# Wider cond products, two more warm-up matmuls and a load on another queue in a gated FFN

**Profile.** How to read it: one execution, slowest core, us unless ns; L and a number is a source line. 1 busy time by engine, 2 the same in 40 slices (tenths; PEclk the granted TensorE clock), 3 DMA queues, 4 the chain that set the end, 5 groups by cost and what they waited for, 6 DMA issues and landing times.

```text
span 214.7 us, 4160 instructions
## 1 busy us (share of the span) xinstructions
PE 210.9 (98%) x1069; PEld 173.3 (81%) x1069; DVE 178.4 (83%) x392; ACT 143.4 (67%) x204; POOL 24.0 (11%) x122
## 2 busy tenths in 40 slices
PE   8999999999999999999999999999999999999994
PEld 4888888788788888888888888888888888888884
DVE  2489989999898948989599777979779895998884
ACT  4269798998657966369575694667753696745631
POOL 1000221001300050001400023000410005000000
PEclk9999999999999999999999999999999999999999
DMA  5992002876478532964439624695229653254565
GB/s 152 334 416 87 5 0 76 275 166 124 98 257 183 150 87 61 259 156 126 97 98 236 151 104 97 225 202 151 67 41 280 157 147 86 72 86 129 176 108 179
DMA packets 75069, 31.69 MB, mean 148 GB/s; under 512 B 64560, under 2 KB 65712, under 8 KB 74928
## 3 DMA queue, kind: packets, MB, share of 16 engines
q1 hardware_dynamic: 74480, 30.88, 53.5%
q10 hardware_dynamic: 576, 0.66, 0.9%
HBM read 19.47 MB, written 12.06 MB: 147 GB/s over the span
## 4 chain that ended last, share of the span: by engine, by line
PE 98%; DVE 0%; POOL 0%; issue 0%; POOLq 0%
PE gate_ps L486 34%; PE val_ps L486 34%; PE y_ps L513 7%; PE gate_ps L431 3%; PE y_ps L431 3%; PE val_ps L431 3%; PE spare_ps L513 2%; PE setup_ps L513 2%; PE setup_ps L486 2%; PE setup_ps L431 2%; PE y_ps L418 1%; PE spare_ps L486 1%; PE spare_ps L431 1%; PE val_ps L599 0%; PE val_ps L584 0%; PE spare_ps L423 0%
## 5 line engine op out<-in xcount | busy, mean ns | idle before, releaser
L617 ACT ACTIVATE gelu<-gate_ps,rs 128x512 f32<-128x512 f32 x58 | 38.8, 675 | 32.9 <-PE gate_ps L486 29.6
L819 DVE TENSOR_TENSOR h<-val_ps,gelu 128x512 f32<-128x512 f32 x57 | 38.7, 680 | 18.0 <-PE val_ps L486 13.1
L626 ACT ACTIVATE h_round<-h,round_bias,quant 128x1024 f32<-128x1024 f32 x28 | 34.9, 1246 | 20.3 <-DVE quant L872 20.2
L486 PE MATMUL val_ps<-up_hi,xs_hi 128*128 128x512 f32 (+1 forms) x108 | 42.7, 395 | 0.0
L486 PE MATMUL gate_ps<-up_hi,xs_hi 128*128 128x512 f32 x108 | 42.0, 389 | 0.0
L486 PE MATMUL gate_ps<-up_lo,xs_hi 128*128 128x512 f32 x108 | 42.0, 389 | 0.0
L486 PE MATMUL gate_ps<-up_hi,xs_lo 128*128 128x512 f32 x108 | 42.0, 389 | 0.0
L486 PE MATMUL val_ps<-up_hi,xs_lo 128*128 128x512 f32 (+1 forms) x108 | 41.9, 388 | 0.0
L486 PE MATMUL val_ps<-up_lo,xs_hi 128*128 128x512 f32 (+1 forms) x108 | 41.9, 388 | 0.0
L636 ACT ACTIVATE h_int<-h_round 128x1024 bf16<-128x1024 f32 x30 | 40.9, 1364 | 0.9
L886 DVE STREAM_TRANSPOSE h_blocks<-h_int 128x512 int32<-128x512 int32 x30 | 33.4, 1112 | 1.3 <-ACT h_int L636 0.9
(11 more groups left out here) (148 smaller groups left out, 253.7 us busy)
## 6 DMA issues: line engine op xcount, KB each, us to landing
block_rows<-h_blocks SPq DMA_DIRECT2D x30, 256.0 KB, 2.1
h_q<-block_rows SPq DMA_DIRECT2D x120, 64.0 KB, 2.6
x_sb<-x_rows SPq DMA_DIRECT2D x8, 512.0 KB, 3.8
xt_sb<-x_cols SPq DMA_DIRECT2D x7, 512.0 KB, 4.6
y_rows<-x_sb SPq DMA_DIRECT2D x14, 256.0 KB, 2.3
up_sb<-up_t SPq DMA_DIRECT2D x3, 512.0 KB, 9.1
down_sb<-down_t SPq DMA_DIRECT2D x1, 1024.0 KB, 11.4
y_rows<-x_sb SPq DMA_DIRECT2D x4, 128.0 KB, 1.8
```

What stands on the lines that cost most here:

```text
L486: mm = nc.tensor.matmul(out[:, 0:columns.stop - columns.start], x_part, up_part[:, n, k, columns], start=(m == 0), stop=(m == len(every) - 1))
L617: nc.scalar.activation(gelu[:, gelu_slot(i, j, c), :], pair(i, j, c)[0][:, :], ACT.Gelu, scale=rs[:, j:j + 1]).then_inc(gelu_ready, 1)
L626: nc.scalar.activation(h_round[:, slot, :], h_of(i, j)[:, 0:FF], ACT.Identity, scale=quant[:, j:j + 1], bias=bias[:, :])\
L819: nc.vector.tensor_tensor(rows[:, columns], pair(i, j, c)[1][:, :], gelu[:, gelu_slot(i, j, c), :], ALU.mult)\
```

**Old kernel.**

- time before: 216.17 us, median of 3 runs (215.06 to 216.48)
- profiled execution: 216.51 us, span 214.7 us
- PE (TensorE matmul) busy: 210.9 us, 98%
- PEld (weight load) busy: 173.3 us, 81%
- DVE (VectorE) busy: 178.4 us, 83%
- ACT (ScalarE) busy: 143.4 us, 67%
- POOL (GpSimd) busy: 24.0 us, 11%
- chain that ended last: PE 98%

**Task.**

```python
scale = cond @ norm_w.T + 1.0
ms = jnp.mean(x * x, axis=-1, keepdims=True)
h = x * (scale[:, None, :] * jax.lax.rsqrt(ms + EPS))
u = h @ up_w.T
val, gate = jnp.split(u, 2, axis=-1)
h = val * jax.nn.gelu(gate, approximate=False)
hq = act_quant(h)               # per row, to -128..127 and back
wq = weight_quant(down_w)       # to -1, 0, 1 and back
y = hq @ wq.T
return y + x
```

**Change tried.** The matmul of scale_product takes 128 columns of the cond_norm tile as its moving operand instead of 16; the first 16 are cond, the others the first 112 columns of norm_w, whose results nobody reads. The one-row matmul that starts the same accumulation is widened to match. Two more warm-up matmuls of 128 columns stand in front of scale_product(0). The load of the second part of cond_norm is issued by ScalarE, between the second and the third piece of the first up weights, instead of by SyncE.

```diff
-WARM_LONG, WARM_SHORT, WARM_LAST = 5, 1, 2
+WARM_LONG, WARM_SHORT, WARM_LAST = 5, 3, 2
...
             sp.dma_start(xt_sb[:, 0, 0, TOK:body_tokens], x_cols[0, :, 0, TOK:body_tokens]).then_inc(xt_first_loaded[1], 16)
-            sp.dma_start(cond_norm_sb[:, COND_FIRST[1]], cond_norm_t[:, COND_FIRST[1]]).then_inc(cond_loaded[1], 16)
             sp.dma_start(xt_sb[:, 0, 1, :], x_cols[0, :, 1, :]).then_inc(xt_loaded, 16)
...
                 pe.wait_ge(cond_loaded[k], 16)
-                nc.tensor.matmul(scale_ps[k][:, 0:batches], norm_sb[:, k, :], cond_norm_sb[:, 0:batches],
+                nc.tensor.matmul(scale_ps[k][:, 0:P], norm_sb[:, k, :], cond_norm_sb[:, 0:P],
                                  start=False, stop=True).then_inc(scale_ps_ready, 1)
...
             for k in range(K):
-                nc.tensor.matmul(scale_ps[k][:, 0:batches], unit[:, :], unit[:, 0:batches], start=True, stop=False)
+                nc.tensor.matmul(scale_ps[k][:, 0:P], unit[:, :], unit[:, :], start=True, stop=False)
...
             for n, (k, columns) in enumerate(FIRST_PIECES):
+                if k == 1:
+                    act.dma_start(cond_norm_sb[:, COND_FIRST[1]], cond_norm_t[:, COND_FIRST[1]])\
+                        .then_inc(cond_loaded[1], 16)
                 act.dma_start(up_sb[:, 0, k, columns], up_t[:, 0, k, columns]).then_inc(up_first_loaded[n], 16)
```

**After the run.** About level: a run takes 0.4% more time than it did.

The changed kernel takes 216.81 us (median of 22, 216.37 to 217.4), the kernel before, in the same rounds, 216.02 us (median of 22, 214.78 to 217.62). The ratio is 1.004 with a 95% interval of 1.0025 to 1.0056: 0.8 us slower, and outside the range that was predicted. The times lie closer together than those of the kernel before.

The account below looks back on a forecast made before the run. TensorE was taken as the bound; an earlier clock rise, limited by data, was to gain 1.0 us: 216.2 - 1.0 = 215.2 us, with 0.2 us named for xt. Forecast 215.3 us, range 214.7 to 216.6 us.

Parts of the forecast that it names:

- What bounds the kernel: Whole span: TensorE, busy for 98%, is the bound; a shift of its first products reaches the end nearly whole.
- The moved load: Opening, ScalarE's queue: first up_hi about 0.45 us later, half of it hidden; earlier issue of xt gains 0.2 us.
- The start: Before the first gate product: warm-ups fill a wait, cond products pay 0.1 to 0.3 us each; gate about 0.3 us later.
- The clock: TensorE's opening: filled thin stretches may bring 2.4 GHz some 3 us sooner, before 7 us; first val product gains 1.0 us.
- After an early rise the data set the pace: Second k: products wait for xs_hi until 8.85 us, last xs_lo ends at 11.48 us; first val product near 12.2 us.
- The sum: Whole time: 216.2 - 1.0 = 215.2 us, with 0.2 us more named for xt and the early delay absorbed in the data wait.

**Why the prediction was wrong.**

The main cause is the moved load. With the cond load alone on ScalarE's queue the kernel took 218.08 us against 215.49 us, a ratio of 1.0107 (1.0067 to 1.0146); with the wider products and the two warm-ups alone it took 215.48 us, 0.9995 (0.9975 to 1.0015). The whole change gives 1.004 (1.0025 to 1.0056): the matmul parts gain nothing by themselves, and with the load moved they go with a smaller loss. What the moved load does is delay the third piece of the first up weights, the 256 KB for the second block k of channels: TensorE's products with it wait until ScalarE has converted it (up_hi), which started at 10.07 us after the change and at 7.41 and 7.96 us in two executions of the kernel before.

- **What bounds the kernel: right.** The prediction said that TensorE bounds it and that a shift of its first products reaches the end. In eight profiles the first val product starts anywhere from 11.99 to 14.05 us, and from there to the end it is always 201.2 to 201.5 us. The times are 203.0 to 203.3 us above that start, so the medians of 216.02 and 216.81 us stand, by an estimate from this, for a first val product near 12.9 us before and 13.7 us after.

- **The moved load: the step that failed.** The prediction gave it two effects, a first up_hi that is later by 0.45 us (it came 0.71 us later, at 4.74 instead of 4.03 us) and a gain of 0.2 us, because the x columns are issued sooner. It put no price on the third piece of up weights, which is issued behind it on ScalarE's queue. That piece was issued at 2.71 us, as the cond load took the place at 2.15 us, and landed 7.34 us later, against 5.2 us before; its conversion started at 10.07 us instead of 7.41 us, and TensorE could not do k = 1 of the first two tiles ahead of it. The x columns, which the prediction took to set the pace, did land sooner, 4.0 us after their issue at 2.00 us (before: 6.2 us after 2.54 us), but that gained nothing. The cond load too came later, at 8.34 us, and held TensorE for 1.08 us. In all four profiles with the cond load in front of the third piece the first val product starts 3.6 us behind that conversion (3.59 to 3.63 us), wherever the clock rose. With the cond load issued behind the third piece, that piece's conversion started at 8.45 us; with SyncE's other loads held back to their old time, at 9.39 us; with the load on SyncE's queue and the matmul parts alone, at 8.02 us. So of the 2.05 us between 8.02 and 10.07 us most, 1.4 to 1.6 us, stems from the cond load standing in front together with the later issue that this brings. The other 0.4 to 0.7 us would be SyncE's larger loads starting sooner, but two executions of one kernel differ by 0.44 and 0.55 us in this start, so that share is not shown.

- **Why the queues collide.** From 4 to 7 us ScalarE's queue sent 192 packets after the change and 195 before, but 0.18 MB instead of 0.30 MB, while SyncE's sent 247 and 249, with 0.64 MB instead of 0.45 MB. The number of packets stayed shared about as before, and the queue with the small ones lost bytes. With the cond load issued behind the third piece, and SyncE's loads as early as after the change, ScalarE's queue moved 0.31 MB again in 211 packets, beside 0.54 MB in 216. With the cond load in front and SyncE's loads held back it moved 0.24 MB in 207. So the cond load's place in the queue takes bytes from the piece behind it, with SyncE's loads early or late; whether SyncE's earlier loads took the rest rests on one profile each. The Trainium skill, "DMA: Bandwidth & Descriptors", section "Queues, rings and completion order", says that SyncE and ScalarE each own one ring on the same 16 DMA engines, and that an engine takes turns between the queues it has work for, a whole packet at a time. Counts as near to each other as 211 and 216, or 192 and 247, in the same 3 us fit with that, but they don't show the turns themselves: the page's packet can hold several rows of a load, while the cond load of 64 rows adds 80 packets to ScalarE's queue here (656 against 576), so that a packet of the profile is no group of rows.

- **The start: the right kind of cost, mis-sized.** The prediction let the two warm-ups hide in a wait for cond and put the first gate product 0.3 us later; it came 0.53 us later (5.28 instead of 4.75 us), and 0.44 us later with the matmul parts alone. The wait of 0.59 us that it relied on was that of the weight load; TensorE itself was busy with warm-ups until 3.63 us, so the cond product moved to 3.94 us. The widened one-row products, which the prediction gave no term, are part of it: the warm-ups start behind them at 1.38 instead of 1.21 us. The pair of cond products then held TensorE 0.73 us instead of 0.54 us.

- **The clock: right on the changed kernel, wrong on the baseline.** The prediction put a gain of 1.0 us on it, and the matmul parts alone gained 0.0 us in the median. It expected the rise to 2.4 GHz before 7 us, and it came near 4.7 us. But it took the rise near 10.1 us, seen in one execution of 216.51 us, for that of the kernel before. A second profile of the unchanged kernel, of 215.22 us, rose near 7.6 us, and started its first val product at 12.20 us; the matmul parts alone, with a rise near 4.7 us, started it at 11.99 us in 215.15 us. Of the 1.3 us between the two profiles that were compared, 1.1 us are thus to be had by the unchanged kernel. Nor does an order of work fix the rise: with SyncE's loads held back TensorE did the same work up to 4.67 us as after the whole change, and rose near 7.7 us. The Trainium skill, "TensorE: Matmul & The Clock Gate", section "The HAM clock gate (the "warmup" mystery)", says that the monitor behind the gate runs freely and doesn't start anew with a kernel, so that the moment of the rise varies; in these two pairs of profiles it does vary, 10.1 against 7.6 us and 4.7 against 7.7 us, though no run shows by what.

- **After an early rise the data set the pace: right.** The prediction said that the products, once at 2.4 GHz, would wait for the x columns of the second k. The matmul parts alone rose 2.9 us sooner than the second profile of the unchanged kernel (4.7 against 7.6 us), yet their first val product came only 0.21 us sooner. Part of the lead was spent on a first gate product 0.41 us later (5.19 against 4.78 us), and part on data: the x columns of the second k were used at 8.34 and 8.52 us, and with the matmul parts alone the product at 10.50 us starts as ScalarE's conversion of the last x columns ends (9.94 + 0.51 us).

- **The sum.** It doesn't add up as written: from 13.30 to 12.2 us there are 1.1 us, the prediction calls them 1.0 us, names 0.2 us more for the x columns and leaves that out of 216.2 - 1.0. Added up with both it would be 214.9 us, farther off still; what decides the miss is the third piece, put at nothing, and the 1.0 us for the clock.

What stays open: the load alone cost 2.6 us in the median, but its two profiled executions took 217.09 and 216.74 us, so what makes its slower ones, up to 218.61 us, was not seen; the granted clock of those reads 1.00. Nor is it shown by which mechanism the matmul parts reduce that loss to the 0.8 us of the whole change. An earlier rise is only argued: in the profiles of the load alone the rise came at 8.6 and 9.3 us and cost nothing behind the third piece, so it could help only in executions that rise later than these.

**What to carry to other kernels.**

Before a small load is put on another queue, look at what is issued behind it there: in this opening 32 KB in front of a 256 KB piece, with the other queue's loads moved forward, delayed the piece's use by 2 us. Where a kernel's times spread by more than the expected gain, as here from 214.8 to 217.6 us in the rounds of the result, one profile is one draw; look at a second one, or at the fastest, before crediting a change with the difference. And an idle time in front of a weight load need not be idle time of TensorE's products: here 0.59 us of it lay under warm-ups that ran until 3.63 us.

**What the runs showed of the hardware.**

- The rise to 2.4 GHz came at 4.7 us in one profile and at 7.7 us in another with the same starts on TensorE up to 4.67 us, and at 7.6 and 10.1 us in two profiles of one kernel; the granted clock read 1.00 in all of them, so only the spacing and durations of products show it (0.82 against 0.54 us for the same three warm-ups).
- The 32 KB cond load, issued at 2.01 us on SyncE's queue and at 2.15 us on ScalarE's, took 3.9 us to land on the first and 6.1 us on the second, where 384 KB had been issued ahead of it, against 164 KB.
- From 4 to 7 us ScalarE's queue moved 0.18 MB in 192 packets with the cond load in front of the third piece, and 0.31 MB in 211 with it behind; SyncE's loads of the first 4 us were issued within 0.05 us of each other in both.
- A pair of cond products with 128 columns instead of 16 held TensorE only 0.19 us longer at the start (0.73 against 0.54 us), though it streams eight times as many columns.
